# Attention heads divided in channel layout, moved there by transfers instead of TensorE transposes

## What was changed

V now holds, for each pair of heads, 16 columns of the even head, 16 of ones, and 16 of the odd head, so the weighing matmul of a head (32 columns as before) gives 16 rows of numerators and 16 equal rows of sums. There are two such tiles, for even and odd batches, and V is no longer copied at the start of a body. After each group of four heads is copied to `heads_t`, SyncE moves its numerator rows to a channel-layout tile `numerators`, five transfers a group with the sums; both kinds of transposes of heads on TensorE are gone. For channels 0 to 127 (groups 0 and 1) one row of sums per head goes to DRAM, is gathered as 128 x 32, inverted once (VectorE), stored, and spread back over 16 partitions each. For channels 128 to 255 all 16 equal rows are moved and VectorE inverts the 128 x 512 tile in four quarters at the start of the next body. VectorE multiplies, ScalarE rounds to the high part, and the low part is made by GpSimd for the first chunk and by VectorE for the second. The stacks of Q and K are loaded by 2 transfers a group instead of 12, from a scratch laid out by part and channel (the Q and K weights' columns are permuted when they are split). The probabilities are kept in three pair slots instead of two slots of two pairs, alpha in one slot instead of two. The norm of the next entry, the entry transposes and the Q/K projections stand earlier in the bodies, the centring of the last batch and the normalisation of batch 2 at other steps in bodies 0 and 1.

```diff
-    ENTRY_T, QK, V = (2, 3), (7, 8, 9, 10), (11, 12)
-    OUT_T, WO, EXIT_T = 4, (5, 6), (11, 12)
-    ENTRY_FILL, OUT_FILL = (M[0], T), (T, M[0])
+
+    ENTRY_T = lambda b: (2, 3) if b == 0 else (1, 2) if b == 1 else (0, 1)
+    MODULATE = lambda b: (2, 3) if b == 0 else (2, 2) if b == 1 else (1, 1)
+    ROUND = lambda b: 5 if b == 0 else 3 if b == 1 else 2
...
+    V = lambda b: (11, 12) if b < 2 else (10, 11)
+    SPLIT_O, WO, NORM_C, EXIT_T = (4, 5), (6, 7), (10, 11), (11, 12)
+
+
+
+    INVERT = (2, 3, 3, 4)
+    INVERT_ROWS, TIMES = lambda b: 21 if b == 0 else 20, lambda b: (26 if b == 0 else 23, 5)
+    ENTRY_FILL = (T, M[0])
+
+    tokens = lambda half: slice(0, L) if half is None else slice(half * 2 * P, (half + 1) * 2 * P)
     NEGATE = 5
 
...
                 sp.wait_ge(qk_hi, b * 4 + n + 1)
                 sp.wait_ge(qk_lo, b * 4 + n + 1)
-                dst = scratch[b:b + 1] if isinstance(b, int) else scratch[bass.ds(b, 1)]
-                sp.dma_start(dst[:, n // 2, n % 2].rearrange("o h q t -> q (o h) t"),
-                             split[:, n % 2].rearrange("q (h t) -> q h t", h=2))\
-                  .then_inc(qk_out[n % 2], DMA)
+
+                which, a = divmod(n, 2)
+                dst, own = scratch[b, a, which], split[:, a]
+                both = dst[0:3:1 + which][0:2]
+                sp.dma_start(both.rearrange("s r p t -> (r p) s t"),
+                             own.rearrange("q (s t) -> q s t", s=2)).then_inc(qk_out[a], DMA)
+                sp.dma_start(dst[2 - which].rearrange("r p t -> (r p) t"), own[:, 0:L])\
+                  .then_inc(qk_out[a], DMA)
...
             def load_stacks(b, g):
                 if g == 0:
                     for slot in range(2):
-                        sp.wait_ge(qk_out[slot], (b + 1) * 2 * DMA)
+                        sp.wait_ge(qk_out[slot], (b + 1) * 4 * DMA)
                 if b == 0:
                     sp.wait_ge(ones_ready, g + 1)
                 wait(sp, st_mm, (b - 1) * STEPS + 8 * g + 8)
-                src = scratch[b:b + 1] if isinstance(b, int) else scratch[bass.ds(b, 1)]
-                for which, dst, parts in ((0, stack_q[g], (0, 0, 1)), (1, stack_k[g], (0, 1, 0))):
-                    for a in range(2):
-                        for i, hl in enumerate(parts):
-                            r = 64 * a + DH * i
-                            rows = src[:, which, a, hl, 32 * g:32 * g + 32, :]
-                            sp.dma_start(dst[r:r + DH, :, :].bitcast(F32),
-                                         rows.rearrange("o (p r) t -> r (o p) t", r=DH))\
-                              .then_inc(stack_in[g], DMA)
+                for a in range(2):
+                    src = scratch[b, a][:, :, :, 2 * g:2 * g + 2, :]
+                    sp.dma_start(k.stack[g][64 * a:64 * a + 3 * DH, :, :, :].bitcast(F32)
+                                 .rearrange("p w j t -> p w (j t)"),
+                                 src.rearrange("w s r j t -> (s r) w (j t)"))\
+                      .then_inc(stack_in[g], DMA)
 
             def store_max(b, g):
                 sp.wait_ge(minus_ready, b * 4 + g + 1)
@@ -1153,6 +1181,40 @@
                         .rearrange("o p (t q) -> o (p t) q", q=P),
...
+            def move_heads(b, g):
+
+                c, r = g // 2, 64 * (g % 2)
+                sp.wait_ge(ht_ready, b * 4 + g + 1)
+                if c:
+                    wait(sp, heads_ready, b * 2 + 1)
+                for i, own in enumerate((DH, 5 * DH)):
+                    if c == 0:
+                        sp.dma_start(k.sums_scratch[b, 0, 4 * g + 2 * i:4 * g + 2 * i + 2, :],
+                                     heads_t[own:own + 2 * DH:DH, :]).then_inc(sums_in, DMA)
+                    else:
+                        sp.dma_start(sums[r + 2 * i * DH:r + 2 * (i + 1) * DH, :],
+                                     heads_t[own:own + 2 * DH, :]).then_inc(sums_in, DMA)
+                wait(sp, o_lo[c], b)
+                for to, own, n in ((0, 0, DH), (DH, 3 * DH, 2 * DH), (3 * DH, 7 * DH, DH)):
+                    sp.dma_start(numerators[r + to:r + to + n, c, :],
+                                 heads_t[own:own + n, :]).then_inc(heads_in, DMA)
+
+            def gather_sums(b):
+                sp.wait_ge(sums_in, (b * 4 + 2) * 2 * DMA)
+                sp.dma_start(head_sums, k.sums_scratch[b, 0].rearrange("h (x y) -> (h x) y", y=32))\
+                  .then_inc(rows_moved, DMA)
+
+            def store_inverse(b):
+                sp.wait_ge(inv_ready, b * 5 + 1)
+                sp.dma_start(k.sums_scratch[b, 1].rearrange("h (x y) -> (h x) y", y=32), head_sums)\
+                  .then_inc(rows_moved, DMA)
+
+            def spread_inverse(b):
+                sp.wait_ge(rows_moved, (b * 3 + 2) * DMA)
+                wait(sp, heads_ready, b * 2)
+                sp.dma_start(sums[:, :], k.sums_scratch[b, 1].unsqueeze(1)
+                             .to_broadcast([NH // 2, DH, L])).then_inc(rows_moved, DMA)
...
             def weigh_values(b, g, t):
                 pe.wait_ge(exp_ready, b * STEPS + 8 * g + 2 * t + 2)
                 if t == 0:
-                    pe.wait_ge(*((v_ready, b) if b else (vn_ready, 2)))
+                    pe.wait_ge(v_ready, b * 2 + 2)
                     wait(pe, ht_ready, b * 4 + g)
                 for j in range(4):
-                    h = 4 * g + j
-                    last = pe.matmul(PV[32 * j:32 * j + 32, :], v[:, t, VW * h:VW * h + 32],
-                                     probs[:, t % 2, j, :], start=t == 0, stop=t == TT - 1)
+                    h, n = 4 * g + j, b * STEPS + 8 * g + 2 * t + j // 2
+                    own = v[b % 2][:, t, h // 2, h % 2:h % 2 + 2, :]
+                    last = pe.matmul(PV[32 * j:32 * j + 32, :], own.rearrange("p a c -> p (a c)"),
+                                     probs[:, n % 3, j % 2, :], start=t == 0, stop=t == TT - 1)
                 last.then_inc(pv_mm, 1)
 
-            def head_transposes(b, g):
-                pe.wait_ge(ht_ready, b * 4 + g + 1)
-                claim("T", heads_ready, b * 4 + g + 1)
-                for t in range(TT):
-                    last = pe.transpose(T[:, t * P:(t + 1) * P], heads_t[:, t * P:(t + 1) * P],
-                                        k.ident[:, :])
-                last.then_inc(heads_mm, 1)
-
-
-            def out_transposes(b, c):
-                pe.wait_ge(heads_ready, b * 4 + 4)
-                claim(("T", 0)[c], o_lo, b * 2 + c + 1)
-                transposes(OUT_FILL[c], heads, c, o_mm)
...
             def project_o(b, i):
-                pe.wait_ge(o_hi, b * 2 + 2)
-                pe.wait_ge(o_lo, b * 2 + 2)
+                half = i if b == LAST else 0
+                pe.wait_ge(o_hi, b * 2 + 2 + half)
+                pe.wait_ge(o_lo[0], b + 1)
+                pe.wait_ge(o_lo[1], b + 1 + half)
                 claim(i, wo_scaled, b * 2 + i + 1)
                 token_major(M[i], act_t, 2 * i, 1536, wo_mm)
...
             def copy_v(b, i):
                 act.wait_ge(v_mm, b * 2 + i + 1)
-                wait(act, v_ready, b - 1)
-                if b == 0:
-                    act.wait_ge(set_ready, 4)
-                act.activation(
-                    (v_next if b else v)[:, 2 * i:2 * i + 2, 0:NH * VW]
-                    .rearrange("p t (h c) -> p t h c", c=VW)[:, :, :, 0:DH],
-                    fill(b, i)[:, :].rearrange("p (t h c) -> p t h c", t=2, c=DH), ACT.Copy)\
-                   .then_inc(vn_ready, 1)
+                wait(act, pv_mm, (b - 1) * 16)
+                act.wait_ge(set_ready, min(b + 1, 2))
+                own = v[b % 2][:, 2 * i:2 * i + 2, :, :, :].rearrange("p t m a c -> p (t m) a c")
+                act.activation(own[:, :, 0:3:2, :],
+                               fill(b, i)[:, :].rearrange("p (n a c) -> p n a c", a=2, c=DH),
+                               ACT.Copy).then_inc(v_ready, 1)
 
             def exp(b, g, i, pair=ST):
-                t, jj = divmod(i, 2)
-                act.wait_ge(st_mm, b * STEPS + 8 * g + i + 1)
-                if jj == 0:
-                    wait(act, pv_mm, b * 16 + g * 4 + t - 1)
-                act.activation(probs[:, t % 2, 2 * jj:2 * jj + 2, :], pair[:, :, :], ACT.Exp,
+                n = b * STEPS + 8 * g + i
+                act.wait_ge(st_mm, n + 1)
+                wait(act, pv_mm, (n - 3) // 2 + 1)
+                act.activation(probs[:, n % 3, :, :], pair[:, :, :], ACT.Exp,
                                scale=DH ** -0.5).then_inc(exp_ready, 1)
 
             def copy_heads(b, g):
                 act.wait_ge(pv_mm, b * 16 + g * 4 + 4)
-                wait(act, heads_mm, b * 4 + g)
+                wait(act, sums_in, (b * 4 + g) * 2 * DMA)
+                wait(act, heads_in, (b * 4 + g) * 3 * DMA)
...
-            def split_o(b, c):
-                act.wait_ge(o_mm, b * 2 + c + 1)
+            def split_o(b, c, half=None):
+                part = tokens(half)
```

(172 more changed lines are left out.)

136 lines of the change are left out of this document (73 added, 63 removed).

## What the kernel has to compute

```python
def _attention(x, W_q, W_k, W_v, W_o):          # 16 heads of 16 channels
    q = split(x @ W_q.T); k = split(x @ W_k.T); v = split(x @ W_v.T)
    attn = softmax(scale * einsum('bnqd,bnkd->bnqk', q, k), axis=-1)
    o = einsum('bnqk,bnkd->bnqd', attn, v)
    return o.transpose(0, 2, 1, 3).reshape(b, l, dm) @ W_o.T
x = x + a_alpha * _attention(_ada_rmsnorm(x, ...), W_q, W_k, W_v, W_o)
return x + f_alpha * _swiglu(_ada_rmsnorm(x, ...), gate_w, hidden_w, out_w, out_b)
```

## Baseline

| | before |
|---|---|
| median time | 1136.5 us (1136.42 to 1136.93, 3 runs) |
| profiled execution | 1136.61 us, span 1134.8 us |
| TensorE busy | 1065.3 us (94%) |
| VectorE busy | 714.8 us (63%) |
| ScalarE busy | 625.4 us (55%) |
| GpSimd busy | 377.7 us (33%) |

### Its profile

The page is one execution under the profiler, slowest core; times in us unless marked ns, Lnnn a source line. Parts: engine busy times, 40 slices in busy tenths (PEclk is TensorE's granted clock), DMA queues, the critical chain, the costliest instruction groups (busy, mean ns, idle before and its releaser), DMA issues.

```text
span 1134.8 us, 18673 instructions
## 1 busy us (share of the span) xinstructions
PE 1065.3 (94%) x6962; PEld 726.0 (64%) x6962; DVE 714.8 (63%) x1069; ACT 625.4 (55%) x979; POOL 377.7 (33%) x314
## 2 busy tenths in 40 slices
PE   5679999999998889999999999999999999989968
PEld 2137887787865435666676666666666666647768
DVE  1257877676477787666666666765676665674242
ACT  0126767767666566555646555655564565564431
POOL 0014467455440742313222412331421242132243
PEclk9999999999999999999999999999999999999989
DMA  9992111101311522211311221121131122100000
GB/s 328 406 272 76 38 38 38 38 19 38 94 51 44 174 80 76 78 39 47 125 44 38 91 76 51 66 75 39 47 129 41 47 89 71 48 11 2 20 10 19
DMA packets 50137, 88.36 MB, mean 78 GB/s; under 512 B 9144, under 2 KB 21432, under 8 KB 47808
## 3 DMA queue, kind: packets, MB, share of 16 engines
q1 hardware_dynamic: 45568, 82.97, 21.7%
q10 hardware_dynamic: 4480, 4.20, 1.5%
HBM read 63.79 MB, written 23.09 MB: 77 GB/s over the span
## 4 chain that ended last, share of the span: by engine, by line
PE 66%; DVE 3%; ACT 3%; issue 3%; POOL 1%; POOLq 0%; ACTq 0%; DVEq 0%
PE fill_pair L81 13%; PE bank L1312 11%; PE fill_pair L82 10%; PE fill_pair L83 10%; PE score_pair L1300 8%; PE score_pair L1281 5%; PE bank L1320 2%; ACT probs L1559 1%; PE score_pair L81 1%; PE score_pair L83 1%; PE score_pair L82 1%; DVE act_t_lo L1729 1%; PE bank L1342 1%; DVE maxes L1703 1%; PE bank L1236 1%
## 5 line engine op out<-in xcount | busy, mean ns | idle before, releaser
L1703 DVE TENSOR_REDUCE maxes<-score_pair 128x2 f32<-128x1024 f32 x238 | 291.6, 1226 | 193.4 <-PE score_pair L1281 192.5
L1559 ACT ACTIVATE probs<-score_pair 128x1024 f32<-128x1024 f32 x250 | 255.3, 1022 | 201.6 <-PE score_pair L1300 201.5
L1868 POOL TENSOR_TENSOR hid_lo<-full_c,hid_hi 128x512 fp32r<-128x512 f32 x64 | 83.2, 1300 | 267.2 <-ACT hid_hi L1582 267.2
L81 PE MATMUL fill_pair<-act_t_hi,wt_hi 128*128 128x256 f32 x512 | 156.9, 306 | 1.4 <-DVE act_t_hi L1680 1.4
L82 PE MATMUL fill_pair<-act_t_lo,wt_hi 128*128 128x256 f32 x512 | 145.3, 284 | 0.0
L83 PE MATMUL fill_pair<-act_t_hi,wt_lo 128*128 128x256 f32 x512 | 145.1, 283 | 0.0
L1312 PE MATMUL bank<-probs,v 128*32 128x512 f32 x1024 | 137.3, 608 | 0.3 <-ACT probs L1559 0.2
L81 PEld LDWEIGHTS fill_pair<-act_t_hi,wt_hi 128*128 128x128 f32 x512 | 98.2, 192 | 59.8 <-issue 57.1
L1300 PE MATMUL score_pair<-stack_q,stack_k 49*128 49x512 f32 x500 | 124.4, 494 | 6.4 <-ACT probs L1559 6.3
L81 PE MATMUL score_pair<-up_hi,h_hi 128*128 128x512 f32 x256 | 104.7, 409 | 1.3 <-POOL h_lo L893 1.3
L83 PE MATMUL score_pair<-up_hi,h_lo 128*128 128x512 f32 x256 | 100.3, 392 | 0.0
(11 more groups left out here) (186 smaller groups left out, 2019.3 us busy)
## 6 DMA issues: line engine op xcount, KB each, us to landing
qk_scratch<-split SPq DMA_DIRECT2D x32, 512.0 KB, 2.8
stack_q<-qk_scratch SPq DMA_DIRECT2D x192, 64.0 KB, 2.2
stack_k<-qk_scratch SPq DMA_DIRECT2D x192, 64.0 KB, 2.2
stage<-wdd_t SPq DMA_DIRECT2D x8, 1024.0 KB, 9.4
stage<-wdu_t SPq DMA_DIRECT2D x8, 1024.0 KB, 11.7
xt<-x_t SPq DMA_DIRECT2D x8, 512.0 KB, 3.8
xres<-x SPq DMA_DIRECT2D x8, 512.0 KB, 5.3
wt_raw<-pieces SPq DMA_DIRECT2D x8, 512.0 KB, 4.2
```

The lines of the kernel that those rows point to most:

```text
L81: pe.matmul(out, left[0], right[0], start=start, stop=False)
L1559: act.activation(probs[:, t % 2, 2 * jj:2 * jj + 2, :], pair[:, :, :], ACT.Exp, scale=DH ** -0.5).then_inc(exp_ready, 1)
L1703: dve.tensor_reduce(out[:, :, 4 * jj + t], pair[:, :, :], axis=AX.X, op=ALU.max).then_inc(max_ready, 1)
L1868: pool.tensor_tensor(out, value, hi, ALU.subtract)\
```

## On the chip

The edit cost 0.54% of the run time.

The kernel after takes 1142.6 us (median of 7 runs, 1140.2 to 1146.0) against 1136.5 us before (median of 7 as well, 1134.8 to 1136.9): ratio 1.0054, 95% interval 1.0043 to 1.0065. It is slower by 6 us where 27 us less were forecast. The profiled execution took 1140.54 us, span 1138.7 us, 3.9 us longer than that of before.

A forecast was written before the change was run, and what follows sets the result against it. The prediction took TensorE to bound the kernel from the second attention body on: 1136.5 - 27 (transposes) - 3 (chain before the output projection) + 3 (new waiting) = 1109.5 us, range 1102 to 1118.

The forecast's parts named there:

- 27 after an allowance: All bodies: 28.3 us for the removed transposes cut to about 27, as three groups lie in the first body, paced partly by ScalarE and VectorE.
- That TensorE binds, and that what leaves it comes off the time: From the second attention body on: TensorE busy 60.00 of 60 us, so work removed from it shortens the time.
- The proviso, that nothing new makes it wait: Condition on the TensorE claim: removed work comes off the time only as long as nothing new makes TensorE wait.
- One group of four transposes at 0.59 us of the path, 48 groups at 28.3 us: Transposes of heads on TensorE: each group of four takes 0.59 us of the path, 48 groups 28.3 us.
- New waiting of 0.4 us for each of eight bodies: Steps 2 to 4, where VectorE's added reciprocals compete with score maxima: 0.4 us a body, 3 us charged in all.
- The reciprocals: VectorE's added work on the second chunk: about 0.87 us per quarter of 128 columns, 3.5 us for a body's four.
- The 4.0 us wait that goes with the output transposes, counted as 3: Ahead of the output projection: TensorE's 4.0 us wait in eight times for transposes, rounding and remainder goes; 3 us counted.
- Transfers with several steps to land, charged nothing: Moves of sums and heads have several steps to land, so no waiting was charged for them.
- The prediction's own counter-case: SyncE's in-order queue delays maxima and reciprocals: 4 us stall in each of eight bodies, 32 against 30 gained, 1138 us; slower 0.04.
- Re-ordered first bodies that may give a little more or less: First bodies: their new order may give a little more or less; no term in the sum.
- The last body left even: Last body: output matmuls of the body before cover the transfers of sums and heads; no gain or loss counted.

## Looking back

### Why the prediction was wrong

The prediction was 1109.5 us from 1136.5: 28.3 us (27 after an allowance) for 192 transposes of heads gone from TensorE, 3 us for the chain of rounding ahead of the output projection, less 3 us of new waiting. Measured were 1142.6 us. Two steps failed most. New waiting was charged 3 us over all bodies and the re-ordered first bodies nothing, where eight steps of body 1 alone lost 8.1 us; and the largest term, the price of a group of transposes, was too high by about 8 us in sum.

**The main cause of the measured outcome** is VectorE's in-order work at the start of body 1, with GpSimd's beside it, which makes TensorE stand; its clock falls with the waits. There steps 0 to 8 went from 20.0 to 28.1 us, more than the loss of the whole span (3.9 us in the profiled runs). Four reciprocals of 0.93 us, four centrings of the last batch moved there from body 0 (2.1 us) and a low part of the heads stretched to 2.07 us beside a GpSimd operation made TensorE wait 3.9 us ahead of the output projection, and the clock was 0.77 over the 30 us around it where it had been 1.00. With the centring and its partner on GpSimd put back in body 0 alone, the kernel took 1137.5 us, 5.1 us less, and the eight steps 22.9 us; with the reciprocals shortened alone 1136.4 us; with both, and the sums of body 0 gathered earlier, 1131.6 us, 0.4% faster than before (interval 0.2 to 0.5%). The short reciprocals leave most columns of the second chunk undivided, so they price the work and are no repair.

**That TensorE binds, and that what leaves it comes off the time.** Right as to the engine in the middle bodies, and they did gain: five bodies took 470.6 us before and 462.3 after. The proviso, that nothing new makes it wait, is what failed.

**One group of four transposes at 0.59 us of the path, 48 groups at 28.3 us.** Mis-sized. Doubling every transpose of heads in the kernel before added 20.2 us, 0.42 us a group. The one piece of the chain that was read as the price includes a tail in which the next matmul already runs; the time from the group's start to that matmul's, 0.41 us, stood in the same trace. If removal gives what adding costs, about 8 us of the forecast never existed.

**New waiting of 0.4 us for each of eight bodies.** The direction was right, the spread over bodies wrong. In a middle body six groups, 2.5 us by the price above, left and 1.6 us were saved, so about 1 us is taken back: 0.4 us in steps 0 to 16 and 0.5 us in steps 24 to 32. The latter can be read in part. They take 22.86 us after and 22.76 before, although a group of transposes is gone, and TensorE now waits there twice for ScalarE's exponentials, 0.4 us in all, where it did not wait before. ScalarE copies the bank of heads (0.60 us) there between two exponentials, and the mean squares of the next entry, moved there from step 30, now stand before the exponential as well (ScalarE's timeline, body 3, step 24); the two weren't separated:

```profile
686.93 0.60 ACT L1632 ACTIVATE heads_t<-bank 128x512 f32<-128x512 f32 x1 [0.23 <-PE bank L1396]
687.42 0.41 ACT L1576 ACTIVATE junk<-xres 128x256 bf16<-128x256 f32 x1
...
689.93 1.01 ACT L1625 ACTIVATE probs<-score_pair 128x1024 f32<-128x1024 f32 x1
```

The reciprocals were sized well (0.87 us forecast, 0.93 measured) and cost a middle body only 0.15 us. What was missed is that body 1 has the same reciprocals and less slack.

**The 4.0 us wait that goes with the output transposes, counted as 3.** Wrong: a new chain of transfer, reciprocal, product, rounding and low part ends at the same projection. TensorE now waits 5.8 us in seven times for its end, besides the 3.9 us in body 1.

**Transfers with several steps to land, charged nothing.** The wait was there in body 0: the 16 KB of gathered sums stood behind 768 KB of stacks and landed after 6 us, with VectorE idle for 3.6 us and TensorE for 3.4. Issued ahead of the stacks they landed in 2.0 us and made no one wait, but the kernel took 1141.2 us against 1142.6, and steps 8 to 24 of body 0 the same 36.4 us as in the kernel that had only the centring put back. So this wait is no shown part of the loss. The prediction's own counter-case named both the shared queue and late reciprocals, but as 4 us in each of eight bodies; they were seen in two stretches only.

**Re-ordered first bodies that may give a little more or less.** This step turned the rest of the gain into a loss: it priced at nothing the one edit, the centring's move, that was worth 5.1 us alone. That edit put 2.1 us of work into the steps where the change had just added 3.7. The re-ordering also moved a Q/K projection ahead of the output projection of body 1, into the bank that the latter needs; by an estimate from the starts in the trace up to 1.9 of the 3.9 us of waiting hang on that, and no run separates it.

**The last body left even.** It was: 64.0 us before and 64.4 after from its start to the end.

**Not in the sum at all** was the clock. Every term was read at 2.4 GHz.

What stays open: about 1.7 us of body 1's first eight steps, and how much of each loss is the clock's, as it also moves between runs of one kernel (granted clock 0.974 to 0.984 and 1140.2 to 1146.0 us in the seven runs). The 1.7 us that body 7 lost (87.4 against 85.6 us) may be the clock's too: with nothing but the centring put back, which is far from that body, it took 85.3 us, with a clock of 0.98 from 1000 to 1040 us where the kernel after had 0.87.

### What to carry to other kernels

Price what leaves a pipelined engine by start-to-start times or by doubling it, not by one piece of a chain. When work goes from the busiest engine to one with slack on average, look at the steps where it lands and at what else the same change puts there: an in-order engine that is 2 us late in a place without slack costs more than 3 us of work in a place with it. A small transfer on which an in-order engine waits is better issued ahead of the bulk loads (2.0 us to land instead of 6.2), though no gain in time was shown for it here. When an operation moves to another engine, look at what stands before it in that engine's order: a 1.26 us low part behind two others kept TensorE waiting 5.2 us. And before a gain in one stretch is put down to an edit, look at the same stretch in a run without that edit.

### What the runs showed of the hardware that was not expected

- The granted clock was 0.77 over 30 us after waits of 1.1, 0.9 and 3.9 us in body 1, where the kernel before had 1.00.
- A pause of 1.4 us of TensorE at 391 to 393 us, which every kernel here has, is not always followed by a fall. From 380 to 400 us the clock was 0.91 in the kernel before, 1.00 in the kernel after and with short reciprocals, and 0.84 to 0.87 in the three with the centring put back, the sums gathered earlier, or all three edits. Over 380 to 430 us these three had 0.90, and the kernels before and after 0.97; the latter's fall came behind its wait of 3.4 us.
- A VectorE operation of 0.69 us with two SBUF inputs took 2.07 and 2.87 us when a GpSimd operation was under way on SBUF, and ended within 0.6 us of that one's end.
- A transfer of 16 KB behind two of 384 KB in one queue landed 6.2 us after its issue, and 2.0 us after it when issued ahead of them.
- Moving the entry's transposes, rounding and projections back by one to three steps cost 62 us (1200.0 against 1137.5 us); 29 us of it are waits for one 1.26 us operation in GpSimd's order.
